# Two gelus of a turn ahead of the q/k norms' logarithm on ScalarE, with table loads for both, and q and k rows turned a chunk later

**Trace summary.** How to read it: one execution, slowest core, us unless ns; L and a number is a source line. 1 busy time by engine, 2 the same in 40 slices (tenths; PEclk the granted TensorE clock), 3 DMA queues, 4 the chain that set the end, 5 groups by cost and what they waited for, 6 DMA issues and landing times.

```text
span 2440.2 us, 56170 instructions
## 1 busy us (share of the span) xinstructions
PE 2147.9 (88%) x22154; PEld 1400.6 (57%) x22154; DVE 1782.6 (73%) x5458; ACT 1042.4 (43%) x3122; POOL 623.6 (26%) x508
## 2 busy tenths in 40 slices
PE   6888888876999999588589999999999999999997
PEld 5777777764788888233245544454444544445443
DVE  5555555557778775789688888888877888878884
ACT  2333333331223232245345654555545555455552
POOL 0000000004223220552542333223332334422330
PEclk9999999999999999799689999999999999999999
DMA  3000000011332221441100000000000000000000
GB/s 146 12 12 12 10 12 12 13 44 42 83 114 83 86 82 31 123 126 44 70 14 14 1 9 13 13 13 1 1 5 1 19 14 18 14 10 18 14 18 18
DMA packets 64035, 84.35 MB, mean 35 GB/s; under 512 B 14564, under 2 KB 52024, under 8 KB 63784
## 3 DMA queue, kind: packets, MB, share of 16 engines
q1 hardware_dynamic: 57256, 63.65, 8.4%
q0 software_dynamic: 6528, 17.25, 2.4%
HBM read 59.38 MB, written 21.50 MB: 33 GB/s over the span
## 4 chain that ended last, share of the span: by engine, by line
PE 27%; DVE 18%; ACT 4%; issue 2%; POOL 0%; DMA 0%; SPq 0%; ACTq 0%; DVEq 0%; POOLq 0%
PE bank L1472 7%; PE bank L1488 4%; PE bank L1546 4%; PE bank L1445 3%; DVE qk_rows L1747 2%; DVE ss L1752 2%; PE bank L1522 2%; PE bank L1535 2%; DVE pr L1780 2%; PE bank L1501 2%; DVE pr L1793 1%; DVE pr L1792 1%; PE bank L1515 1%; PE bank L1513 1%; DVE pT L1798 1%
## 5 line engine op out<-in xcount | busy, mean ns | idle before, releaser
L1390 POOL TENSOR_TENSOR qk_rows<-qk_rows,rs 128x512 f32<-128x512 f32 x128 | 162.5, 1269 | 741.4 <-DVE rs L1751 741.4
L677 ACT ACTIVATE gelu<-p_h,b 128x360 f32<-128x360 f32 x192 | 107.6, 561 | 273.4 <-PE p_h L618 263.6
L1780 DVE CUSTOM_DVE_ANT_0 pr<-bank,mask 128x128 f32<-128x128 f32 (+1 forms) x512 | 158.5, 349 | 52.0 <-PE bank L1515 50.5
L1472 PE MATMUL bank<-xn_hi,w1f_hi 128*128 128x512 f16 (+1 forms) x352 | 136.8, 389 | 37.1 <-ACT on L1645 32.2
L241 ACT ACTIVATE t_f<-p_f 128x32 f32<-128x32 f32 x256 | 50.4, 197 | 268.0 <-PE p_f L169 268.0
L750 POOL DMA_INDIRECT rin<-h_rows,tok x72 | 108.5, 1507 | 205.7 <-PE p_t L604 168.2
L1445 PE MATMUL bank<-wqkv_hi,hs_hi 128*128 128x512 f16 x384 | 146.5, 382 | 13.1 <-DVE wqkv_lo L1281 13.1
L304 DVE SCALAR_TENSOR_TENSOR keep<-t_f,cell 128x32 f32<-128x32 f32 x256 | 49.4, 193 | 148.5 <-ACT t_f L241 148.5
L634 PE MATMUL p_y<-w_hi,hid_hi 128*120 128x256 f16 x576 | 157.1, 273 | 0.0
L634 PE MATMUL p_y<-w_hi,hid_lo 128*120 128x256 f16 x576 | 157.0, 273 | 0.0
L634 PE MATMUL p_y<-w_lo,hid_hi 128*120 128x256 f16 x576 | 157.0, 273 | 0.0
(11 more groups left out here) (306 smaller groups left out, 6804.7 us busy)
## 6 DMA issues: line engine op xcount, KB each, us to landing
w_raw<-in_L_ffn_W SPq DMA_DIRECT2D x16, 1024.0 KB, 9.2
expert_rows<-yout SPq DMA_DIRECT2D x24, 360.0 KB, 3.1
xt<-in_xT_tb SPq DMA_DIRECT2D x4, 1024.0 KB, 10.2
h_rows<-rows SPq DMA_DIRECT2D x32, 128.0 KB, 1.7
xr<-in_x_rows SPq DMA_DIRECT2D x8, 512.0 KB, 5.3
x_kept<-x SPq DMA_DIRECT2D x16, 256.0 KB, 3.2
x_chunk<-x_kept SPq DMA_DIRECT2D x16, 256.0 KB, 2.7
out_features<-x SPq DMA_DIRECT2D x16, 256.0 KB, 2.2
```

The lines of the kernel that those rows point to most:

```text
L677: nc.scalar.activation(gelu[u % 3][:, :], p_h[u % 3][:, :], ACT.Gelu, bias=b1[c // CPE][:, j:j + 1], scale=1.0 / E_SCALE).then_inc(gelu_re ...
L1390: nc.gpsimd.tensor_tensor(t, t, rs[m % 2][:, :], ALU.add).then_inc(added, 1)
L1472: last = mm(out, w1[f // NP_][a][:, k, o:o + size], xn[b][:, k, :], start=(k == 0 and a + b == 0), stop=(k == KD - 1 and a == 1))
L1780: last = V.tensor_tensor_reduce(out=pr[g][b % 3][:, i:j], in0=bank[S_BANKS[g]][:, i:j], in1=mask[:, i:j], scale=-1.0, scalar=3e38, op0=ALU ...
```

**Starting point.**

| what | value |
|---|---|
| time, median of 3 runs | 2441.71 us |
| the profiled execution, its own time | 2442.18 us |
| span of the profiled execution | 2440.2 us |
| mean granted TensorE clock | 0.974 of full speed |
| busy: TensorE (PE) / VectorE (DVE) / ScalarE (ACT) / GpSimd (POOL) | 88% / 73% / 43% / 26% |
| first and last Ln of the norms (L1682, 16 of them) | start at 1198.2 and 2341.9 us |
| one gelu (L1645) / one copy to qkT (L1689) / one table load | 685 / 599 / 1283 ns mean |
| table loads at L1645 / at L1703 | 16 / 15 |
| last instruction of VectorE's gates in the turn shown below | 1674.78 us, 0.68 us long |

**Task.**

```python
h = shift_token(x)
q, k, v = jnp.split(h @ wqkv, 3, axis=-1)             # to 8 heads of 64
q = l2norm(q) * qs; k = l2norm(k) * ksc
q, k = rotary_xpos(q, k)
x = x + local_attention(q, k, v) @ wo                 # windows of 128, own and previous
h = shift_token(x)
h = layer_norm(h) * lg + lb
a, g = jnp.split(h @ w1 + b1, 2, axis=-1)             # 682 columns each
x = x + (a * gelu(g)) @ w2 + b2
```

**Modification.** ScalarE loads the gelu table after the v copy of the third window, runs the gelus of chunks 0 and 1 ahead of the norms' Ln, loads the table of Ln and Exp, runs both, and loads the gelu table again. TensorE turns the q and k rows 0 and 1 after chunk 3, rows 2 to 4 after chunk 4 and rows 5 to 7 after chunk 5, where it turned two after each of the chunks 2 to 5. ScalarE copies the first four turned rows after the gelu of chunk 4, where it copied two after chunk 3 and two after chunk 4.

```diff
--- before.py
+++ after.py
@@ -1471,8 +1471,8 @@
                         for a, b in HALVES:
                             last = mm(out, w1[f // NP_][a][:, k, o:o + size], xn[b][:, k, :], start=(k == 0 and a + b == 0), stop=(k == KD - 1 and a == 1))
                     last.then_inc(g_done if half else a_done, 1)
-                if attends and c >= 2:
-                    for m in (2 * c - 4, 2 * c - 3):
+                if attends:
+                    for m in ((), (), (), (0, 1), (2, 3, 4), (5, 6, 7))[c]:
                         turn_qk(f + 1, m)
 
         def ffn_down(f, m, c0, c1, attends=True):
@@ -1678,25 +1678,31 @@
                 S(vv[t][:, :], bank[QB(3 * t + 2)][:, :], ACT.Copy, scale=W_BACK).then_inc(v_ready, 1)
                 if t == 0 and ffn is not None:
                     squares(f)
+                if t == 2 and ffn is not None:
+                    nc.scalar.preload_act_table_set("gelu_and_others")
+            if ffn is not None:
+                act.wait_ge(b1_ready, ffn[0] + 1)
+                gelus(f, 0, 2)
+                nc.scalar.preload_act_table_set("natural_log_exp_and_others")
             act.wait_ge(nrm_ready, 2 * n + 1)
             S(nrm[:, :, :, :], nrm[:, :, :, :], ACT.Ln).then_inc(nrm_ready, 1)
             act.wait_ge(nrm_ready, 2 * n + 2)
             wait(act, normed, 8 * n)
             S(rn[:, :, :, :], nrm[:, :, :, :], ACT.Exp, scale=-0.5).then_inc(rn_ready, 1)
+            if ffn is not None:
+                nc.scalar.preload_act_table_set("gelu_and_others")
 
             def turned(m):
                 act.wait_ge(qk_turned, 8 * n + m + 1)
                 S(qkT[m % 2][:, :, (m // 2) * WIN:(m // 2 + 1) * WIN], bank[TURN_BANKS[m % 4]][:, :].rearrange("p (c t) -> p c t", c=HC),
                   ACT.Copy).then_inc(qkT_ready, 1)
 
-            if ffn is not None:
-                act.wait_ge(b1_ready, ffn[0] + 1)
-            for c in range(FK):
+            for c in range(2, FK):
                 if ffn is not None:
                     gelus(f, c, c + 1)
-                if 3 <= c < FK - 1:
-                    turned(2 * c - 6)
-                    turned(2 * c - 5)
+                if c == FK - 2:
+                    for m in range(4):
+                        turned(m)
             for m in range(4, 2 * NQ):
                 turned(m)
             if ffn is not None:
```

**Effect.** The edit saved 1.6% of the run time.

| | before | after |
|---|---|---|
| time, median (4 runs each) | 2442.26 us | 2403.32 us (2401.48 to 2405.16) |
| ratio, with 95% interval | | 0.9837 (0.9824 to 0.9849) |
| profiled execution, own time / span | 2442.18 / 2440.2 us | 2401.48 / 2399.7 us |

What follows compares the result with a forecast made beforehand. Turns that project a new chunk and run the old one's feed-forward were taken as bound by a chain of waits; 2.7 us a turn times 15 is 41 us, less 1 to 2 us: 2402 us, range 2394 to 2415.

Steps and rivals of the forecast that it cites:

- The stall goes: TensorE's up products, turns with projection and feed-forward: the 2.14 us wait for the first gelu goes, in each of 15 turns.
- The price, 1.2 us later for the norms, isn't paid: Load, logarithm and exponential end 1.2 us later, GpSimd's multiplications at 1669.5; rows, asked for from 1663.6 to 1670.6, don't wait.
- The first load falls into ScalarE's idle time: ScalarE, before the early gelus: the first table load falls into 1.67 us in which ScalarE idles anyway.
- VectorE's gates end near 1672.8 and leave a microsecond to the scores: VectorE's gates, moved up 2.6 us, end near 1672.8 and don't hold the scores, whose first result comes a microsecond after.
- 1 to 2 us off for turns that fit less well: Allowance taken off the 41 us gain of the 15 turns, for turns that fit less well than the one examined.
- The other side: Norms' 1.2 us delay sets turn ends, or squares need a load back: 1.25 us lost per turn, near 2460 us; slower 0.04.

**Why the prediction was right, and which of its steps were off.**

The forecast was 2402 us and faster; 2403.32 us was measured. The main cause is the one that it named: TensorE no longer stalls ahead of the third gate product for a gelu that was queued behind the norms' logarithm, exponential and a table load. That stall was 2.14 or 2.15 us in each of 15 turns; from start to start of the matmuls it cost 2.31 us, as the idle time is counted from the modelled end of the last matmul.

- *The stall goes.* Right. With only the order of the turned rows changed it stayed at 2.14 or 2.15 us in every turn; with only the gelus moved ahead it was gone and the kernel took 2413.48 us, 27.7 less.
- *The price, 1.2 us later for the norms, isn't paid, since the rows are asked for later.* Right (the logarithm starts 1.19 us later in its turn), and the later order is what makes it so: with the gelus ahead and the rows turned at the old places, TensorE waited 0.84 us for GpSimd and each turn lost 1.28 of 2.76 us in all. The order alone is worth 0.44 us a turn. 2.31 + 0.44 is 2.75; 2.76 was measured and 2.7 forecast.
- *The first load falls into ScalarE's idle time.* Right: 1.67 us of idling became 0.38.
- *VectorE's gates end near 1672.8 and leave a microsecond to the scores.* Off. The forecast kept every duration. In the same turn, with the 15.77 us added by which it starts earlier now, the gates end near 1673.4: GpSimd's multiplications and split lie beside five of the six subtractions that end the gates, where they lay beside four (96 of them take 116.1 us in all in place of 107.8), and VectorE waits 0.24 us for the first scores where it waited 0.96. GpSimd's eight multiplications take 10.12 us in place of 9.49. Neither set the end of the turn, but with a single early gelu, and so 1/norm 1.2 us earlier, the gates did in eight turns.
- *1 to 2 us off for turns that fit less well.* This is the term that was mis-sized. Six turns of the last layer gave back 9.5 us: GpSimd's split of the next chunk, 1.8 to 2.8 us later in its turn, met VectorE's scaling of the probabilities, 2.75 us earlier, and instructions of 0.28 and 0.35 us took 0.7 to 1.3. With the rows turned at the old places, and so VectorE only 1.48 us earlier, it met at most the last 0.3 us of the split in five of the six turns, and these gave nothing back. With the two additions ahead of that split left out the kernel took 2394.66 us and all those turns gave nothing back.
- *The granted clock had no term.* In four turns of the profiled execution before, TensorE ran at half the clock for some microseconds behind the stall, 1.68 us each; no such turn in its place is left after. These 6.7 us came on top, and together with 1.9 us outside the 15 turns nearly cancel the 9.5. That sum is of the two profiled executions (40.5 us; the medians differ by 38.9). The forecast had neither term at its size, and that the total came out 1.3 us from it is luck: the two misses have opposite signs.
- *The other side (the delay of the norms or a load back for the squares, 2460 us)* didn't come: the squares ran under the gelu table with no load, and TensorE waited for none of the later rows.

Left open: in which turns the clock halves. Each profile is one execution, four turns of 15 in one kernel with the stall and two in the other.

**What to carry to other kernels.**

An activation queued in order behind the work of another branch can stall TensorE for as long as that work outlasts the matmuls that have a free bank (here 2.14 us). A table load that fits an idle stretch was a cheap way to take the stall out. Move the consumer of what gets delayed at the same time: without that, each turn lost 1.28 of 2.76 us again, 0.84 of them in a new wait. After an engine is sped up, look at what the shared helpers do at the moment where it now arrives: here a loss of a quarter of the gain came from two engines that had missed each other by 2.1 us before.

**What the runs showed of the hardware.**

- VectorE and GpSimd slow each other. A TENSOR_SCALAR of 128x128 f32 took 0.28 us alone and 0.97 beside GpSimd's TENSOR_TENSOR, the cast of 128x512 to f16 0.43 and 1.29 us, the subtraction to f16 0.69 and 1.41 us; GpSimd's eight multiplications took 9.49 us, and 10.12 with more of VectorE's gates beside them. In the opening turn, which has no feed-forward, the same TENSOR_SCALAR lasted as long as a long instruction of GpSimd that it met, in both kernels (of the kernel before, one timeline for each engine):

```profile
1218.06 3.82 DVE L1792 TENSOR_SCALAR pr<-pr,rinv 128x128 f32<-128x128 f32 x1
```

```profile
1218.07 3.73 POOL L1285 TENSOR_SCALAR raw_w<-raw_w 128x1386 f32<-128x1386 f32 x1
```

  By the Trainium skill, "SBUF — State Buffer", section "Who interferes with whom", tensor_scalar and cast can take both port pairs of VectorE, one shared with GpSimd, and a VectorE instruction with two SBUF inputs contends with a GpSimd one that reads SBUF; the trace agrees for all three VectorE instructions.
- A table load costs 1.28 us and nothing visible around it: load at 1642.28, the logarithm at 1643.57, 1.29 us later. The Trainium skill, "ScalarE: Activation LUTs", section "What ACT_TABLE_LOAD costs", adds a drain of 1.38 us to the load, 2.66 us for a switch. The trace doesn't show that drain, neither here nor at the load at 1644.13, whose gelu starts at 1645.43; the measurement decides.
- TensorE's granted clock fell to 0.50 (1.2 of 2.4 GHz) behind a stall of 2.15 us in some turns and stayed at 1.00 behind the same stall in others. After the change it fell again in the attention of turn 11, where TensorE had waited 0.52 and 0.75 us for the slow scalings, and that turn gave back 2.6 us and not 1.3. The stretch of the kernel after (start:end, length, the busy time of PE, PEld, DVE, ACT and POOL with the number of instructions, granted clock, DMA share, GB/s):

```profile
2031.50:2034.50 3.00, 2.93 (x12) 1.76 (x14) 2.57 (x15) 2.03 (x8) 0.00 (x0) 0.52 0.00 0
```
